# Mixture of experts in one block, with slot tables from one-hot products and results added by accumulating DMA

## The diff under test

The three blocks become one. The logits are made as 8 x 512 with the router's weights stationary and turned back. The routing runs in five groups of token tiles while later batches are still being turned. Slot tables no longer go through DRAM: for each of the 64 columns GpSimd makes a one-hot of the slot's low part, VectorE one of its high part times the token number and times the weight, and TensorE multiplies them, summing in PSUM. A further set of 16 small products finds, for every expert, a token that unused slots may add zeros to. The turning of the next chunk is spread: one tile ahead of each output tile. x is copied to the output by DRAM-to-DRAM transfers, and each output tile, scaled by its slots' weights, is added to the output's rows by an accumulating indirect DMA, of which each waits for the one before. Hardware loops (`Fori`) become Python loops.

```diff
-def mixture(nc, h_in, x_in, x_out, router_w, router_b, w1, w2, b1, b2, gate, consts, spill):
-        route(...); experts(...); combine(...)
+def mixture(nc, h_in, x_in, x_out, router_w, router_b, w1, w2, b1, b2, gate, consts):
...
+        NL = 4
+        one_low = gf[:, 0:NL * P].rearrange("p (u c) -> p u c", u=NL)
+        one_high = gf[:, NL * P:NL * P + NL * 2 * NE].rearrange("p (u v c) -> p u v c", u=NL, v=2)
...
+        GROUPS = [(0, 8), (8, 8), (16, 8), (24, 4), (28, 4)]
...
+        @block.sync
...
+            sp.wait_ge(s_sum, B)
+            sp.dma_start(raw2[:], w2[0]).then_inc(s_raw2, 16)
+            for b in range(B):
+                sp.dma_start(x_out[b], x_in[b]).then_inc(s_copy, 16)
...
+        @block.gpsimd
+            def add(j):
+                if j == 0:
+                    pool.wait_ge(s_target, 1)
+                    pool.wait_ge(s_copy, B * 16)
+                else:
+                    pool.wait_ge(*added(j - 1))
+                pool.wait_ge(s_out, j + 1)
+                pool.indirect_dma_start(rows_out, bass.IndirectOffsetOnAxis(target_i[:, j:j + 1], 0),
+                                        out[:, j % CT, :], None, compute_op=ALU.add).then_inc(s_add[j % CT], 16)
+            for u, (a, m) in enumerate(GROUPS):
+                pool.wait_ge(s_place, u + 1)
+                for q in range(a * TOP, (a + m) * TOP):
+                    if q >= NL:
+                        pool.wait_ge(s_pair, q - NL + 1)
+                    pool.tensor_scalar(one_low[:, q % NL, :], iota[:, 0:P], low[:, q // TOP, q % TOP:q % TOP + 1], None,
+                                       ALU.is_equal).then_inc(s_one_low, 1)
+                if u == 0:
+                    w1_low(0)
+            pool.wait_ge(s_slot_i, 1)
+            gather(0)
...
+            for n in range(CHUNKS):
+                e, c = n // CE, n % CE
+                if n + 1 < CHUNKS:
+                    gather(n + 1)
+                if c == 0:
+                    w2_low(e)
+                if c == CE - 1 and e + 1 < E_N:
+                    w1_low(e + 1)
+                for s in range(CT):
+                    add(n * CT + s)
...
+        @block.vector
+            def one_hot_high(q):
+                t, k = q // TOP, q % TOP
+                if q >= NL:
+                    dve.wait_ge(s_pair, q - NL + 1)
+                for v, value in enumerate((token[:, t:t + 1], weight[:, t, k:k + 1])):
+                    ins = dve.tensor_scalar(one_high[:, q % NL, v, :], iota[:, P:P + NE], high[:, t, k:k + 1], value,
+                                            ALU.is_equal, ALU.mult)
+                ins.then_inc(s_one_high, 1)
...
+            def take_out(n, s):
+                j = n * CT + s
...
+                if j >= CT:
+                    dve.wait_ge(*added(j - CT))
+                dve.tensor_tensor(out[:, s, :], po[:, j % 2, :], b2_row[:], ALU.add).then_inc(s_sum_out, 1)
+                dve.wait_ge(s_sum_out, j + 1)
+                dve.tensor_scalar(out[:, s, :], out[:, s, :], slot_weight[:, j:j + 1], None, ALU.mult).then_inc(s_out, 1)
...
+            for u, (a, m) in enumerate(GROUPS):
+                choose(u)
+                find_place(u)
+                for q in range(a * TOP, (a + m) * TOP):
+                    one_hot_high(q)
+            dve.wait_ge(s_pair, PAIRS)
+            dve.tensor_copy(slot_token_i[:], pw[:, 0:NE]).then_inc(s_slot_i, 1)
...
+            find_fillers()
...
+        @block.tensor
+            def logits(b):
...
+                for d in range(DT):
+                    mm = pe.matmul(po[0:E_N, b % 2, :], rw[:, d, :], h_t[:, b % 2, d, :], start=(d == 0), stop=(d == DT - 1))
...
+            def pair(q):
+                pe.wait_ge(s_one_low, q + 1)
+                pe.wait_ge(s_one_high, q + 1)
+                pe.matmul(pw, one_low[:, q % NL, :], one_high[:, q % NL].rearrange("p v c -> p (v c)"), start=(q == 0),
+                          stop=(q == PAIRS - 1)).then_inc(s_pair, 1)
...
+            for n in range(CHUNKS):
+                e, c = n // CE, n % CE
+                pe.wait_ge(s_xt_lo, (n + 1) * CT)
+                if c == 0:
+                    pe.wait_ge(s_w1_lo, e + 1)
+                for f in range(FT):
+                    into_hidden(n, f)
+                if n == 0:
+                    pe.wait_ge(s_target, 1)
+                if c == 0:
+                    pe.wait_ge(s_w2_lo, 2 * e + 2)
                 for s in range(CT):
+                    if n + 1 < CHUNKS:
+                        turn_x(n + 1, s)
+                    out_of_hidden(n, s)
```

More of the change, by code:

```diff
@@ L1932, in route @@
-def route(nc, h_in, router_w, router_b, gate, consts, tokens, token_of, slot_of, weight):
+def mixture(nc, h_in, x_in, x_out, router_w, router_b, w1, w2, b1, b2, gate, consts):
+    rows_h = h_in.rearrange("b s d -> (b s) d")
+    rows_out = x_out.rearrange("b s d -> (b s) d")
     with ExitStack() as ctx:
         def sb(name, shape, dt=F32):
[L1936 to L1944, removed]
+            return ctx.enter_context(nc.sbuf_tensor("e_" + name, shape, dt))
+        sem = stage_semaphores(nc, ctx, "e_")
+        HALF = CW // 2
+        W2CUT = FT // 2
+        NE = SLOTS // P
+        TE = NE // E_N
+        PAIRS = NT * TOP
+        raw1 = sb("raw1", [P, DT, F])
+        raw2 = sb("raw2", [P, FT, D])
+        w1_hi = sb("w1_hi", [P, DT, F], F32R)
+        w1_lo = sb("w1_lo", [P, DT, F], F32R)
+        w2_hi = sb("w2_hi", [P, FT, D], F32R)
+        w2_lo = sb("w2_lo", [P, FT, D], F32R)
+        b1_all = sb("b1_all", [P, E_N, FT])
+        b2_row = sb("b2_row", [P, D])
+        ident = sb("ident", [P, P])
+        x = sb("x", [P, 2, CT, D])
+        xt_hi = sb("xt_hi", [P, DT, CW], F32R)
+        xt_lo = sb("xt_lo", [P, DT, CW], F32R)
+        g = sb("g", [P, 2, CW])
+        g_hi = sb("g_hi", [P, FT, CW], F32R)
+        g_lo = sb("g_lo", [P, FT, CW], F32R)
+        out = sb("out", [P, CT, D])
@@ L1945, in route @@
         rw = sb("rw", [P, DT, E_N])
-        rb = sb("rb", [P, E_N])
-        ident = sb("ident", [P, P])
+        rb = sb("rb", [E_N, 1])
         before = sb("before", [P, P])
         ones = sb("ones", [P, P])
-        expert = sb("expert", [P, NT, E_N])
-        spare = sb("spare", [P, NT, TOP])
-        token_id = sb("token_id", [P, NT], I32)
+        iota = sb("iota", [P, 2 * P])
+        token = sb("token", [P, NT])
         gate_col = sb("gate_col", [P, 1])
         tanh_g = sb("tanh_g", [P, 1])
-        zeros = sb("zeros", [P, (SLOTS + T * TOP) // P], I32)
@@ L1965, in route @@
         kept = sb("kept", [P, NT, TOP])
[L1966 to L1973, removed]
+        place_i = sb("place_i", [P, NT, TOP], I32)
+        place = sb("place", [P, NT, TOP])
+        low = sb("low", [P, NT, TOP])
@@ new lines, in mixture @@
+        high = sb("high", [P, NT, TOP])
+        slot_token_i = sb("slot_token_i", [P, NE], I32)
+        slot_token = sb("slot_token", [P, NE])
+        slot_weight = sb("slot_weight", [P, NE])
+        count = sb("count", [P, E_N])
+        last_i = sb("last_i", [P, E_N], I32)
+        last = sb("last", [P, E_N])
+        other = sb("other", [P, 2, E_N])
+        other_rank = sb("other_rank", [P, 2, E_N])
+        other_token = sb("other_token", [P, 2, E_N])
+        filler = sb("filler", [P, E_N])
@@ L1974, in route @@
+        pl = [ph[:, 0, v, 0:NT * E_N].rearrange("p (t e) -> p t e", e=E_N) for v in range(2)]
+        pr = ph[:, 1, 1, 0:NT * E_N].rearrange("p (t e) -> p t e", e=E_N)
+        pw = ph[:, 1, 0, 0:2 * NE]
+        p_count = po[:, 1, 0:E_N]
+        p_other = po[:, 1, 2 * E_N:4 * E_N].rearrange("p (t e) -> p t e", e=E_N)
+        p_fill = po[:, 1, 4 * E_N:5 * E_N]
         s_const = sem("s_const")
-        s_h = [sem("s_h0"), sem("s_h1")]
+        s_b1 = sem("s_b1")
+        s_h = [sem(f"s_h{i}") for i in range(2 * CT)]
@@ new lines, in mixture @@
+        s_fill_low = sem("s_fill_low")
+        s_fill = sem("s_fill")
+        s_target = sem("s_target")
+        s_copy = sem("s_copy")
+        s_raw1 = sem("s_raw1")
+        s_raw2 = sem("s_raw2")
+        s_w1_hi = sem("s_w1_hi")
+        s_w1_lo = sem("s_w1_lo")
+        s_w2_hi = sem("s_w2_hi")
+        s_w2_lo = sem("s_w2_lo")
+        s_b2 = sem("s_b2")
+        s_x = [[sem(f"s_x{c}{s}") for s in range(CT)] for c in range(2)]
+        s_xt_hi = sem("s_xt_hi")
+        s_xt_lo = sem("s_xt_lo")
@@ new lines, in mixture @@
+        s_xpt = sem("s_xpt")
+        s_ph = sem("s_ph")
+        s_g = sem("s_g")
+        s_g_hi = sem("s_g_hi")
+        s_g_lo = sem("s_g_lo")
+        s_po = sem("s_po")
+        s_sum_out = sem("s_sum_out")
+        s_out = sem("s_out")
+        s_add = [sem(f"s_add{s}") for s in range(CT)]
+        block = ctx.enter_context(nc.Block())
+        GROUPS = [(0, 8), (8, 8), (16, 8), (24, 4), (28, 4)]
+        last_batch = [(a + m) // ST - 1 for a, m in GROUPS]
+        group_of = [min(u for u in range(len(GROUPS)) if last_batch[u] >= b) for b in range(B)]
```

(249 more changed lines are left out.)

510 lines of the change are left out of this document (144 added, 366 removed).

## The program it belongs to

```python
x = x + jnp.tanh(g_ffn[1]) * _L1_ffn_ref(_layernorm(x), ...)

def _L1_ffn_ref(x, router_w, router_b, w1, b1, w2, b2):   # E 8, K 2, d 512, F 1024
    xf = x.reshape(-1, d)                                  # T = 4096 rows
    probs = jax.nn.softmax(xf @ router_w + router_b, axis=-1)
    topk_p, topk_i = jax.lax.top_k(probs, K)
    topk_p = topk_p / jnp.clip(topk_p.sum(-1, keepdims=True), 1e-09)
    ...
    rank = jnp.arange(A) - starts[se]                      # place of a token in its expert
    keep = rank < cap                                      # cap 1280
    slot = jnp.where(keep, se * cap + rank, E * cap)
    buf = jnp.zeros((E * cap + 1, d), x.dtype).at[slot].set(xf[st])
    h = jax.nn.gelu(jnp.einsum('ecd,edf->ecf', buf, w1) + b1[:, None, :], approximate=False)
    eo = jnp.einsum('ecf,efd->ecd', h, w2) + b2[:, None, :]
    w = jnp.where(keep, sw, 0.0)[:, None]
    return jnp.zeros_like(xf).at[st].add(eo_flat[slot] * w)
```

## The kernel as it stood

| what | value |
|---|---|
| time, median of 3 runs | 4422.93 us (4422.6 to 4431.57) |
| profiled execution, its own time | 4432.17 us |
| span of the profiled execution | 4430.4 us |
| TensorE busy | 3676.4 us, 83% of the span |
| VectorE, ScalarE, GpSimd busy | 53%, 36%, 37% |
| mean granted TensorE clock | 0.899 |

### One profiled run, no edit

The page is one execution under the profiler, slowest core; times in us unless marked ns, Lnnn a source line. Parts: engine busy times, 40 slices in busy tenths (PEclk is TensorE's granted clock), DMA queues, the critical chain, the costliest instruction groups (busy, mean ns, idle before and its releaser), DMA issues. The chain is left out here.

```text
span 4430.4 us, 53000 instructions
## 1 busy us (share of the span) xinstructions
PE 3676.4 (83%) x18745; PEld 2591.4 (58%) x18745; DVE 2340.9 (53%) x4145; ACT 1578.6 (36%) x2589; POOL 1641.8 (37%) x1400
## 2 busy tenths in 40 slices
PE   6999999984999970897799999997339999999980
PEld 3444444433888750785455555555338888888870
DVE  5666676654556879666566666662112222222224
ACT  2444444431235757212233433342022232233310
POOL 2666656662116917002243343331341112222205
PEclk8999999987999985998799999996569999999995
DMA  3333333322556735643233333333012122112218
GB/s 120 86 105 100 101 101 104 84 73 99 178 183 201 243 124 196 213 159 127 77 94 103 103 99 102 100 92 114 19 66 87 62 88 88 53 61 88 88 36 303
DMA packets 241185, 500.47 MB, mean 113 GB/s; under 512 B 45376, under 2 KB 64016, under 8 KB 235856
## 3 DMA queue, kind: packets, MB, share of 16 engines
q1 hardware_dynamic: 213184, 408.41, 30.0%
q10 hardware_dynamic: 13824, 50.34, 2.8%
q0 software_dynamic: 13968, 39.11, 2.7%
HBM read 264.27 MB, written 132.23 MB: 89 GB/s over the span
## 5 line engine op out<-in xcount | busy, mean ns | idle before, releaser
L417 ACT ACTIVATE a_probs<-a_pst 128x512 f32<-128x512 f32 (+3 forms) x1024 | 462.4, 503 | 995.4 <-PE a_pst L936 508.9
L673 DVE TENSOR_REDUCE a_negmax<-a_pa 128x2 f32<-128x1024 f32 x256 | 313.7, 1226 | 255.2 <-PE a_pa L919 254.6
L936 PE MATMUL a_pst<-a_q_stack,a_k_stack 97*128 97x512 f32 (+3 forms) x1024 | 376.3, 430 | 33.9 <-issue 18.6
L548 POOL TENSOR_TENSOR a_acc<-a_acc,a_probs 128x512 f32<-128x512 f32 x256 | 321.3, 1287 | 147.5 <-ACT a_probs L417 147.5
L670 DVE CUSTOM_DVE_ANT_0 a_pa<-a_pa,a_mask_row 128x384 f32<-128x384 f32 (+2 forms) x512 | 225.3, 482 | 272.2 <-PE a_pa L919 271.9
L936 PEld LDWEIGHTS a_pst<-a_q_stack,a_k_stack 97*128 97x128 f32 x1024 | 184.1, 194 | 266.1 <-ACT a_probs L417 164.3
L2338 DVE TENSOR_TENSOR e_g_lo<-e_g,e_g_hi 128x640 fp32r<-128x640 f32 x128 | 149.1, 1174 | 343.7 <-ACT e_g_hi L2305 343.7
L2372 PE MATMUL e_ph<-e_xt_hi,e_w_hi 128*128 128x320 f32 x1024 | 317.1, 310 | 14.7 <-POOL e_w_lo L2273 14.7
L2372 PE MATMUL e_ph<-e_xt_hi,e_w_lo 128*128 128x320 f32 x1024 | 316.9, 309 | 0.0
L2372 PE MATMUL e_ph<-e_xt_lo,e_w_hi 128*128 128x320 f32 x1024 | 316.9, 309 | 0.0
L1895 PE MATMUL b_pd<-m_up_hi,b_p_hi 128*128 128x512 f32 x384 | 150.2, 391 | 156.9 <-DVE b_p_lo L1841 156.9
(11 more groups left out here) (261 smaller groups left out, 9126.9 us busy)
## 6 DMA issues: line engine op xcount, KB each, us to landing
b_raw<-up_raw SPq DMA_DIRECT2D x96, 512.0 KB, 4.2
a_q_stack<-a_qk_hi SPq DMA_DIRECT2D x512, 64.0 KB, 2.0
a_k_stack<-a_qk_hi SPq DMA_DIRECT2D x512, 64.0 KB, 2.0
e_raw<-in_w SPq DMA_DIRECT2D x16, 2048.0 KB, 12.4
gate_raw<-f_out ACTq DMA_DIRECT2D x48, 512.0 KB, 2.6
f_work<-gate_raw SPq DMA_DIRECT2D x96, 256.0 KB, 4.5
up_raw<-f_out ACTq DMA_DIRECT2D x48, 512.0 KB, 4.4
expert_out<-e_out SPq DMA_DIRECT2D x16, 1280.0 KB, 5.9
```

Of the source, the lines that this page charges most:

```text
L417: act.activation(probs[:, k % 2, j, 0:(q1 - q0) * P], pst[:, n % NS, q0 * P:q1 * P], ACT.Exp, scale=SCALE).then_inc(s_exp, 1)
L548: pool.tensor_tensor(acc[:, j, :], probs[:, 0, j, :] if k == 1 else acc[:, j, :], probs[:, k % 2, j, :], ALU.add).then_inc(s_add_p, 1)
L673: dve.tensor_reduce(negmax[:, j:j + 2, q:q + 1], pa[:], AX.X, ALU.max).then_inc(s_max, 1)
L936: mm = pe.matmul(out[:, q0 * P:q1 * P], k_stack[0:NR, y % 2, j, k * P:(k + 1) * P], q_stack[0:NR, y % 2, j, q0 * P:q1 * P], start=True, st ...
```

## Measured

Run time went down by 5.9%.

The changed kernel takes 4165.73 us (median, 4162.9 to 4168.23) where the kernel before takes 4426.92 us on the same chips: a ratio of 0.941, with a 95% interval of 0.9393 to 0.9426.

What follows compares the result with a forecast made beforehand. The prediction took routing's DRAM trip, then gather and first weights, then TensorE, then DMA in the combining block as limits; 53 + 47 + 102 = 202 us gained, about 4221, plus 10 for waits: 4231 us, range 4180 to 4300.

Steps and rivals of the forecast that it cites:

- 53 us ahead of the first product: Mixture's start: DRAM trip replaced by 64 one-hot products, first product near 3237 us; gain some 53 us, 15 either way.
- 47 us from spreading the turning: Products of the mixture: spreading the turning gives back nearly all of TensorE's 47 us idle, at a granted clock of 0.96.
- 102 us from the combining block: Mixture's end: the 117 us block goes but for last accumulating transfer, scaling and barrier, about 15 us; gain 102.
- 10 us for waits behind the adds: Products: adds run one at a time on GpSimd's queue, ahead of next gather and w2's low half; 10 us added.
- the 165: Routing: last slot put at about 165 us after the start, where it was 204; first product 26 us later.
- The larger loss: Slower case: GpSimd's queue runs late, TensorE waits some 28 us for each of seven experts, 4430 us; slower 0.03.
- adds of 13 us: Slower case's premise: an accumulating add takes about 13 us, where a plain indirect transfer lands in 6.5 to 7.3 us.

## Afterwards

### Why the gain was larger than predicted

The forecast was 4231 us, a gain of 192, from three gains and one cost: 53 us ahead of the first product, 47 us from spreading the turning, 102 us from the combining block, less 10 us for waits behind the adds. Measured, it is 261 us by the medians, and 258 within the mixture of the two traces.

**The combining block: right.** With the changed kernel's adds replaced by plain stores and the old block put behind, 119.0 us follow the last product; the changed kernel has 10.4. It is the largest single gain, 107.5 us against 102 forecast, because the block ran behind the products with no TensorE work beside it.

**Spreading the turning: right in kind, its size wrong.** The step that failed was "Spreading the turning gives back nearly all of the 47 us idle". It counted TensorE's waits and not what each does to the clock. With the turning put back into a batch, the products took 1028.0 us in place of 948.2: 49 us more of idle time and 31 us more of busy time for the same products, at a granted clock of 0.95 in place of 0.99. The term is 80 us, not 47. In the kernel before, a batch with 3 us of gaps was followed by a stretch at 0.86, though TensorE was busy in all of it. The Trainium skill's page "TensorE: Matmul & The Clock Gate" ("HAM oscillation — how this bites in real kernels") describes this cost: a wait between bursts lets the clock gate throttle, and the next burst starts cold, each time anew. The trace agrees in kind, with the 0.86 and the 31 us; the page's example waits for DMA, where the longest of these waits was 2.8 us, for VectorE.

**Start to first product: right in kind, too small.** The forecast had the last slot 165 us after the start; it came at 143 us, and the first product 24 us later, where 26 was forecast. The second failed step is the 165, for which the forecast gives no working. What the runs show in its place: in the changed kernel the last logits are done 108 us after the start, and the columns still left then need 35 us more. With the old 8-column form of the logits put back, the last slot came at 170 us and the first product 27 us later than in the changed kernel, so the 165 fits the old form. That form ran at a granted clock of 0.59; the kernel before spent 80 us there at 0.50 with TensorE busy for 78; the changed kernel had stretches at 1.00. But the clock is only about half of the 27 us, by an estimate from that run: its logits products took 48.3 us where 31 would do at the higher level, and small bias products that neither kernel has took TensorE another 13.7. Replacing the DRAM trip did pay: run as one group, the 64 columns took 38 us where the trip took 92.

**The overlap of the routing: a loss.** Run in one group behind the last logits, with w1's low half made early, the routing reaches the first product 17.3 us sooner than in the change's five groups. With the five groups kept and only w1's low half moved, it is 7.5 us sooner. So 10 us are the groups' own. Each group repeats VectorE's chain, for which TensorE waits 21.2 us in five groups and 17.5 in one; what makes up the rest of the 10 us is not shown.

**Waits behind the adds: the mechanism right, its size too small.** The forecast named adds ahead of the gather and of w2's low half, with 10 us for it and a way to 28 us for each expert. TensorE waits 13.4 us in all for that low half, in six waits. Without the adds, the copy of x and the scaling, the products are 24.5 us shorter: 14.8 us of idle time and 9.7 us of busy time at a clock of 1.00. The larger loss needed adds of 13 us, a figure that the forecast took from no row; they land in 4.8 us in the median.

**What stays open.** The products with w2 follow each other every 0.2267 us in place of 0.2343, both at a clock of 1.00: 15 us over 1920 products, unforeseen. Shifting the buffers left it unchanged, and so did putting the batch or the plain stores back.

The main cause: the gain is the sum of three stretches, 107.5 us behind the products, 73.7 in them and 76.7 ahead of them. Of the 66 us beyond the forecast, 5.5 lie behind the products, 23.7 ahead of them, where the form of the logits and the clock under it had a part, and 36.7 in the products: 32.8 more from the turning, nearly all of it TensorE's clock, and 14.6 from the closer products, less 14.5 that the adds, the copy and the scaling cost beyond the 10 forecast. That leaves 3.8 us open; these parts come from different runs and need not add up.

### What to carry to other kernels

When a batch of small TensorE work waits, once in every chunk, for its results to be read out of PSUM, count the slower stretch behind each gap as well as the gap: here 31 us beside 49 us. A stretch that is nearly all busy can still be at half its pace, so read the granted clock before carrying its time over to another form of the same work. Overlapping a chain with earlier work by cutting it into groups pays only where the groups cost less than they hide; here one group was 10 us faster than five.

### What the runs showed of the hardware

A GpSimd instruction can hold up a VectorE one for its whole length: one 128x64 VectorE instruction took 8.38 us beside a GpSimd subtraction of 8.80 us, where its kind takes 0.22 us, and in the products one for the low half of g, of 0.82 us, took up to 9.33 us. The Trainium skill's page "SBUF — State Buffer" ("Who interferes with whom") says that a VectorE instruction with two inputs in on-chip memory contends with a GpSimd instruction that reads it, and calls the shared ports an exclusive lock. The trace agrees; both of these have two such inputs.

TensorE was granted 0.50 of its clock, the level of 1.2 GHz, for 80 us in the routing of the kernel before, though it was busy for 78 of them, doing 128-column transposes and 8-column products. With 512-column products among the transposes the changed kernel had a stretch of 13 us at 1.00, and the kernel with one routing group 0.93 over all of its turning and logits; with the 8-column products put back it was 0.59.

Accumulating transfers landed in 4.8 us in the median, but one that shared the DMA engines with 2 MB of weights took 10.8 us, and GpSimd waited 9.5 us for it.
